# Value products of a whole tile in one block, with two more buffers for the turned probabilities

## The edit

In rounds 0 to 6 the value products of a tile's four units stand in one block, in steps 6, 10, 14 and 18; before they stood two by two in steps 4, 6, ..., 18. In these steps both turns of unit n-2 are moved behind the block, ahead of the last quarter. The turned probabilities of units 2 and 3 of a tile get buffers in tiles 6 and 7 of `a_hi`, `a_lo` (query tiles 1 and 2) or `b_hi`, `b_lo` (query tiles 0 and 3), whichever the deep layers do not hold at that time; a copy waits for the products of the unit four back instead of two. The attention of the first sequence (a = 0) is left as it was.

```diff
@@ -148,6 +148,11 @@
         stage_a = sb("stage_a", [P, SLOTS, SLOT], at=a_at)
         stage_b = sb("stage_b", [P, 6, SLOT], at=b_at + 2 * NF * SEQ * 4)
+        PT_a = [sb(f"PT_a{n}", [P, 2, UH, P], at=a_at + (n * NH + NH - 2) * SEQ * 4) for n in range(2)]
+        PT_b = [sb(f"PT_b{n}", [P, 2, UH, P], at=b_at + (n * NH + NH - 2) * SEQ * 4) for n in range(2)]
         ks_at = used[0]
         Ks = sb("Ks", [P, PAIRS, SEQ], F32R)
@@ -223,6 +228,16 @@
         def unit_scores(n, lo=0, hi=KEYS):
             return Sm[:, n % SM_RING, :, lo:hi]
+        def turned(a, n):
+            i, g = n // GROUPS, n % GROUPS
+            if a == 0 or g < 2:
+                return PT[:, n % 2]
+            return (PT_a if i in (1, 2) else PT_b)[g - 2][:, :, :, :]
+        def turned_free(a, n):
+            return UNITS * a + (n - 1 if a == 0 else max(n - GROUPS + 1, 0))
         bank = [ctx.enter_context(nc.psum_tensor(f"bank{i}", [P, 512], F32)) for i in range(8)]
         MISC = bank[6]
@@ -674,7 +689,7 @@
                     for c in range(UH):
                         col = f * P + 32 * c
                         mm = nc.tensor.matmul(out[32 * c:32 * c + 32, :], v[:, i - 1 + side, col:col + 32],
-                                              PT[:, n % 2, side, c, :], start=(g == 0 and side == 1),
+                                              turned(a, n)[:, side, c, :], start=(g == 0 and side == 1),
                                               stop=(g == GROUPS - 1 and side == (0 if i else 1) and i < 2),
                                               skip_group_check=True)
                 if g == GROUPS - 1:
@@ -810,19 +825,24 @@
                     scores(a, n)
                 if with_f and n < DEEP:
                     deep_quarter(r, n, 0, general)
-                if with_a and 0 <= t < UNITS:
+                values = with_a and (n % 4 == 2 if with_f else n % 2 == 0)
+                if with_a and 0 <= t < UNITS and not (values and with_f):
                     turn_cur(a, t)
                 if with_f and n < DEEP:
                     deep_quarter(r, n, 1, general)
-                if with_a and 0 <= t < UNITS:
+                if with_a and 0 <= t < UNITS and not (values and with_f):
                     turn_prev(a, t)
                 if with_f and n < DEEP:
                     deep_quarter(r, n, 2, general)
-                if with_a and n % 2 == 0:
-
-                    for u in (n - PV_LAG - 1, n - PV_LAG):
+                if values:
+                    for u in range(n - PV_LAG - (3 if with_f else 1), n - PV_LAG + 1):
                         if 0 <= u < UNITS:
                             weighted_values(a, u)
+                if values and with_f and 0 <= t < UNITS:
+                    turn_cur(a, t)
+                    turn_prev(a, t)
                 if with_a and n == UNITS + 2:
                     ln2_transposes(r, 1)
                 if with_f and n < DEEP:
@@ -942,8 +962,8 @@
             def keep_prev(a, n):
                 act.wait_ge(prev_turned, LATER * a + n - GROUPS + 1)
-                wait(act, pv_done, UNITS * a + n - 1)
-                nc.scalar.copy(PT[:, n % 2, 0, :, :].rearrange("p c q -> p (c q)"), bank[4][:, :])\
+                wait(act, pv_done, turned_free(a, n))
+                nc.scalar.copy(turned(a, n)[:, 0, :, :].rearrange("p c q -> p (c q)"), bank[4][:, :])\
                     .then_inc(prev_kept, 1)
             def keep_globals(a, i):
@@ -1146,8 +1166,8 @@
             def keep_cur(a, n):
                 dve.wait_ge(cur_turned, UNITS * a + n + 1)
-                wait(dve, pv_done, UNITS * a + n - 1)
-                nc.vector.tensor_copy(PT[:, n % 2, 1, :, :].rearrange("p c q -> p (c q)"), bank[5][:, :])\
+                wait(dve, pv_done, turned_free(a, n))
+                nc.vector.tensor_copy(turned(a, n)[:, 1, :, :].rearrange("p c q -> p (c q)"), bank[5][:, :])\
                     .then_inc(cur_kept, 1)
             def keep_heads(a, i):
```

## The program it belongs to

```python
x = x + attn(layernorm(x))      # qkv, rotary, masked softmax, values, out_w
h = layernorm(x)
h = silu(h @ w1.T * w1_s) * (h @ w2.T * w2_s)    # 256 -> 1024
h = gelu(h @ h1.T * h1_s)                        # 1024 -> 1024, exact gelu
h = gelu(h @ h2.T * h2_s)                        # 1024 -> 1024
x = x + h @ w3.T * w3_s                          # 1024 -> 256
```

## Where the time went without the edit

| | |
|---|---|
| time, median of three | 1101.81 us |
| profiled execution: its time, its span | 1101.9 us, 1100.1 us |
| mean granted TensorE clock | 0.988 of full speed |
| TensorE busy | 1066.2 us, 97% of the span |
| ScalarE busy | 720.7 us, 66% |
| VectorE busy | 633.9 us, 58% |
| GpSimd busy | 459.5 us, 42% |
| chain that ended last, by engine | PE 88%, ACT 7%, DVE 3%, issue 1% |

### Profiler output for the unedited kernel

One profiled execution on the slowest core, in us unless ns is written; L12 is line 12 of the kernel. 1 busy time (PEld: TensorE's weight loads), 2 busy tenths in 40 slices (PEclk: granted clock), 3 DMA queues, 4 the chain that ended last, 5 costly groups with the idle time before them and its releaser, 6 DMA issues.

```text
span 1100.1 us, 21643 instructions
## 1 busy us (share of the span) xinstructions
PE 1066.2 (97%) x7602; PEld 875.8 (80%) x7602; DVE 633.9 (58%) x1988; ACT 720.7 (66%) x1776; POOL 459.5 (42%) x652
## 2 busy tenths in 40 slices
PE   5778999999999999999999999999999999999998
PEld 3446977889788987889778897788978898888887
DVE  5774656555665556655676555655666554555322
ACT  4874767756769559586586675875676855966422
POOL 5541535324634336254282353622554332423433
PEclk9798999999999999999999999999999999999999
DMA  8966459565473555554565545736546365432540
GB/s 320 336 231 203 161 157 296 174 193 172 157 212 102 183 172 189 176 155 135 171 222 155 160 168 153 234 101 207 163 152 205 94 195 172 125 107 66 185 134 21
DMA packets 112797, 190.16 MB, mean 173 GB/s; under 512 B 7216, under 2 KB 66864, under 8 KB 111664
## 3 DMA queue, kind: packets, MB, share of 16 engines
q1 hardware_dynamic: 112256, 182.45, 52.3%
q10 hardware_dynamic: 432, 6.29, 1.3%
HBM read 150.97 MB, written 45.09 MB: 178 GB/s over the span
## 4 chain that ended last, share of the span: by engine, by line
PE 88%; ACT 7%; DVE 3%; issue 1%; POOL 0%; DMA 0%; ACTq 0%; DVEq 0%; POOLq 0%
PE bank L772 39%; PE bank L742 11%; PE bank L799 6%; PE bank L676 5%; PE bank L545 5%; PE bank L642 4%; PE bank L612 4%; PE bank L650 4%; PE bank L576 2%; PE bank L701 2%; ACT Sm L939 2%; ACT a_act L959 1%; ACT a_hi L960 1%; PE bank L689 1%; PE bank L685 1%
## 5 line engine op out<-in xcount | busy, mean ns | idle before, releaser
L939 ACT ACTIVATE Sm<-Sm,smin 128x260 f32<-128x260 f32 (+2 forms) x512 | 241.3, 473 | 164.1 <-DVE smin L1135 163.8
L772 PE MATMUL bank<-b_hi,W 128*128 128x512 f32 x512 | 214.2, 418 | 0.2 <-POOL b_lo L1413 0.2
L772 PE MATMUL bank<-a_hi,W 128*128 128x512 f32 x512 | 208.5, 407 | 0.1
L772 PE MATMUL bank<-b_lo,W 128*128 128x512 f32 x512 | 201.7, 394 | 0.0
L772 PE MATMUL bank<-a_lo,W 128*128 128x512 f32 x512 | 201.0, 393 | 0.0
L1150 DVE COPY PT<-bank 128x512 f32<-128x512 f32 x128 | 87.8, 686 | 128.8 <-PE bank L676 118.6
L742 PE MATMUL bank<-x_hi,W 128*128 128x256 f32 x512 | 124.9, 286 | 0.0
L742 PE MATMUL bank<-x_lo,W 128*128 128x256 f32 x512 | 123.4, 283 | 0.0
L1422 POOL TENSOR_TENSOR a_lo<-a_act,a_hi 128x256 fp32r<-128x256 f32 x128 | 94.0, 738 | 62.2 <-ACT a_hi L990 62.1
L1135 DVE CUSTOM_DVE_ANT_0 Sm<-bank,msk,gmin 128x256 f32<-128x256 f32 x256 | 108.2, 479 | 11.0 <-PE bank L629 5.6
L772 PEld LDWEIGHTS bank<-b_hi,W 128*128 128x128 f32 x512 | 96.4, 188 | 18.2 <-issue 2.8
(11 more groups left out here) (120 smaller groups left out, 2193.6 us busy)
## 6 DMA issues: line engine op xcount, KB each, us to landing
W<-w_scratch SPq DMA_DIRECT2D x168, 512.0 KB, 4.0
qk_scratch<-split SPq DMA_DIRECT2D x56, 512.0 KB, 4.0
Qs<-qk_scratch SPq DMA_DIRECT2D x112, 128.0 KB, 4.3
Ks<-qk_scratch SPq DMA_DIRECT2D x14, 1024.0 KB, 9.2
w_scratch<-in_ffn_w SPq DMA_DIRECT2D x22, 512.0 KB, 6.9
x_in<-in_x SPq DMA_DIRECT2D x8, 512.0 KB, 7.6
stage_a<-in_ffn_w ACTq DMA_DIRECT2D x2, 2048.0 KB, 11.2
x<-in_x SPq DMA_DIRECT2D x8, 512.0 KB, 3.9
```

Of the source, the lines that this page charges most:

```text
L772: mm = nc.tensor.matmul(bank[n % 2][:, :], lhsT.bitcast(F32) if general else lhsT, rhs, start=(kk == 0 and part == 0), stop=(kk == NH - 1 ...
L939: ex = nc.scalar.activation(row, row, ACT.Exp, bias=smin[:, r, c:c + 1], scale=-1.0, accum_out=rowsum[:, i % 2, col:col + 1])
```

## Timing with the edit

Slower: a run takes 0.93% more time than it did.

The change made the kernel 0.9% slower: 1111.92 us median of four runs (1105.82 to 1114.25) against 1101.78 us, a ratio of 1.0093 with a 95% interval of 1.0053 to 1.0134. The forecast was 1094 us, with a range of 1088 to 1100 us.

What follows compares the result with a forecast made beforehand. TensorE, 88% of the chain, was taken to set the end. Terms of -7.3, -5.1 and +5.6 us, less a part of 3 us, gave about 8 us down: 1094.0 us, range 1088 to 1100.

Steps and rivals of the forecast that it cites:

- TensorE sets the end, so what leaves its stream is gained: Whole kernel: TensorE is 88% of the chain and hardly idles, so gains must come from its stream or a wait in it.
- The saving of the merged blocks: Seven rounds with deep layers and attention: narrow products directly behind a value block cost 0.26 us extra; 28 such costs, 7.3 us, go.
- the start inside a block: Inside each value block: a start may add some 0.1 us each to the saving, an estimate, up to 3 us.
- The wait of 5.1 us that the buffers were to free: Step 12: TensorE waits for ScalarE's copy, 5.1 us in five waits; separate buffers for units 2 and 3 gain nearly all.
- The cost of the later copies: Steps 6, 10, 14: copies start about 1.3 us later; some 0.8 us may become a wait each round, 5.6 us in all.
- The way to the other side that was named: Late copies delay ScalarE in steps 6 and 14, step 8 arrives 1 us sooner; two waits each round, 1105 us; slower 0.07.

## Afterwards

### Why the prediction was wrong

The main cause: taking the value products out of steps 8 and 16 uncovered ScalarE's chain. In the kernel before, TensorE ran these products while ScalarE finished its table load, its GELU and its copies, and GpSimd split the last tile; in step 8 the split ended 0.09 us before the product that reads it. With the block gone TensorE came 1.35 us sooner to that place, the split ended only 0.22 us sooner, and TensorE waited. It is shown by taking the GELU, and with it the table loads, out of both kernels: the change then was faster by 10.7 us in seven rounds (890.2 against 900.9 us; 1089.97 against 1098.82 us in all), where with the GELU it is slower by 8.3 us (912.1 against 903.8 us). What the GELU costs the change is thus 22.0 us, and the kernel before only 2.9 us. In one round the change loses 1.4 us of this in step 8 and 1.7 us between step 15 and the round's end. In step 8 the missing block is the reason: the loss stays the same with the turns at their old places, and with the new buffers alone, blocks and turns as before, only 0.2 us is lost there. At the round's end the later turns have a share: with the old pairs of blocks kept, they alone cost 0.8 us there. The block taken out of step 12 cost the change nothing.

- "TensorE sets the end, so what leaves its stream is gained": the first half held before the change, where TensorE had no listed wait in these seven rounds. The second half is the step that failed: the removed blocks were taken as pure gain, and what they stood in front of was left out of the sum. In its place the runs showed 13.1 us of listed waits of TensorE in the seven rounds, where there were none. A busy TensorE at 97% says that nothing else was later than it, not by how much; here it was 0.09 us in step 8.
- The saving of the merged blocks (28 times 0.26 us, 7.3 us, and up to 3 us more): right in kind, and near the upper end. With the GELU taken out of both kernels the change saved 10.7 us, or 0.38 us for each of the 28 merged pairs, in all four places of a round alike (0.33 to 0.44 us). The two kernels also differ in the buffers and the turns, and no run separates the start inside a block. The 0.26 us were read behind one block; in the same chain the four products behind the block of step 4 take 1.12 us and not 1.20 us. With the GELU in place, the merge of step 4 into step 6 was kept (0.33 us) and so was that of step 12 into step 14; what the other two saved was lost again, and more, in the waits. The Trainium skill, page "TensorEngine Tiling (Array Packing)", section "Key Properties", says that a change of tiling mode drains TensorE; the trace has blocks of 32-column products between 128-column ones, each pair worth the 0.38 us above, but no run shows whether a drain is what they cost.
- The wait of 5.1 us that the buffers were to free: misplaced. All five waits lie ahead of round 0, in the attention of the first sequence, which the change leaves alone; after it the same five are there, with 5.5 us. A total over the whole span was read as one of the stage in question. The buffers alone, with pairs and turns as before, won 1.7 us in the seven rounds.
- The cost of the later copies, 0.8 us in each round in step 16, 5.6 us in all: the wait came, at 0.58 us a round as listed, and with pairs of blocks kept, late turns cost 5.0 us in the seven rounds, close to the estimate. But it is not the main cause: with blocks of four and the turns back at their old places the seven rounds still took 911.2 us, 7.4 us more than before, since the wait moved to step 14 (0.63 us) and that of step 8 stayed (0.94 us). Beside blocks of four late turns cost 0.9 us only, so the two prices don't add up.
- The way to the other side that was named, "step 8 loses its products and so reaches the new layer's last tiles 1 us sooner", was the mechanism that won, but for the late copies' part in step 8: ScalarE's chain there stood at the same place with the turns early and late (62.73 and 62.74 us into the round). It was given too small a chance, and its 1105 us were too little, as the two losses were larger: a loss of 1.4 us in step 8 and of 1.7 us from step 15 to the round's end, as the change with and without GELU differ there.
- In the sum over seven rounds: buffers -1.7 us, blocks of four with early turns +9.1 us, late turns beside them +0.9 us, in all +8.3 us. Taken in the other order, the late turns cost +5.0 us and the blocks of four beside them +5.0 us. The medians differ by some 2 us more; that part lies outside the rounds, where executions of one kernel differ too (round 0 began at 106.25 us and at 110.56 us in two profiles of the change).

### What to carry to other kernels

Before work is taken from between two steps of the bounding engine, look at what it stood in front of: compare, in that step, the end of the last producer (here a split by GpSimd at the end of ScalarE's chain) with the start of its reader. If the gap is as small as here (0.09 us), the work is filler: taking it away gained nothing in that step until the chain beside it was made shorter. And read a wait's total for the window in which the change acts, not for the span.

### What the runs showed of the hardware

A switch between exponential and GELU costs ScalarE a table load of 1.28 us each way. A plain copy in the place of the GELU took 78 of 94 table loads and 103.7 us from ScalarE (719.4 to 615.7 us busy) in the change. The Trainium skill, page "ScalarE: Activation LUTs", section "What ACT_TABLE_LOAD costs", gives 1283 ns for the load, as here, and about 1380 ns of drain beside it. The drain isn't seen here: a load began 0.02 us after the copy ahead of it ended (301.16 to 301.18 us), and the GELU started 1.29 us after the load did; the measured 1.3 us a switch decides.

Rounds of one kernel repeat to some 0.1 us in two profiles (912.13 and 912.06 us for seven), while whole times of it spread over 8 us. In the first 105 us, ahead of round 0, where TensorE is busy for 66 to 70 of the first 95 us, the granted clock averages 0.86 to 0.93 over those 95 us in the eight profiles, that is, it is at 1.2 GHz in some stretches (0.50 from 30 to 35 us, before and after), and these differ from run to run (from 85 to 90 us it is 0.51 before and 1.00 after, with TensorE busy for 5.0 and 4.6 of the 5 us); from 105 to 1080 us it is 1.00 (2.4 GHz) in every one. So kernels that differ in the rounds are better told apart by the rounds.
